# Cross attention on eight cores: maxima copied from 112 rows, value weights landed in one run, and a new order of all steps and banks

## The diff under test

- The transposed maxima `m_t` fill 112 partitions in place of 84: a fourth part of zeros, cleared once, is transposed with the three parts, `q_stack` has 112 rows in place of 108, and the load of the maxima writes 16 of them. The scores still read 108.
- The value weights of the image, object and other segments land in one run of 1280 elements per partition (`packed`) in place of the first 320 columns of each of four rows.
- The text tokens' buffers are laid out ahead of the image tokens', right behind the part under the first 10 pairs of probabilities, and `inv_stack`, `inv_part`, `inv_rest` and `den` stand ahead of the residual. The waits follow: the first denominators wait for all values but the last tile and no longer for the stored values, and the exponentials wait for a part of the values in two places.
- The order of all steps and the choice of all PSUM banks are new.

```diff
+VALUES_BEFORE = {FIRST_PAIRS: len(tiles_of(0, TXT)), 19: NVT - 1}
...
-LD_TXT = ((0, 4, 37, 32),)
-LD_WK = ((0, 10, 5, 14),)
-LD_WK_IP = ((23,),)
-LD_WQ = ((19,),)
-LD_IP = ((54,),)
-LD_SHIFT = ((564, 134),)
-LD_WV = ((60,),)
-LD_X = ((14,), (41,), (103,), (233,), (428,), (571,), (649,), (776,))
-V_STORE = ((346, 353, 484, 496, 595, 630, 680, 687, 697),)
-HI_TXT = ((39, 66, 141, 145),)
-FIRST_AT = ((73, 164, 176, 189),)
-IP_AT = ((212, 237, 298),)
-HI_WQ = ((98,),)
-HI_WK = ((42, 58, 78, 153),)
-V_AT = ((253, 280, 387, 422, 449, 476, 533, 572, 674),)
-V_COPY = ((292, 334, 430, 475, 479, 571, 591, 681, 693),)
-X_AT = ((71,), (157,), (292,), (394,), (505,), (633,), (755,), (940,))
-Q_AT = ((122, 131, 141), (202, 227, 271), (333, 344, 378), (439, 467, 494), (555, 594, 620), (686, 714, 744), (805, 910, 928), (1090, 1105, 1186))
-END = 1947
...
+LD_TXT = ((7, 17, 22, 38),)
+LD_WK = ((12, 17, 21, 30),)
+LD_WK_IP = ((26,),)
+LD_WQ = ((7,),)
+LD_IP = ((12,),)
+LD_SHIFT = ((256, 260),)
+LD_WV = ((58,),)
+LD_X = ((26,), (47,), (245,), (337,), (526,), (588,), (736,), (747,))
+V_STORE = ((322, 397, 403, 575, 582, 723, 730, 758, 776),)
+HI_TXT = ((70, 119, 134, 193),)
+FIRST_AT = ((116, 148, 174, 203),)
+IP_AT = ((218, 233, 249),)
+HI_WQ = ((87,),)
+HI_WK = ((105, 122, 130, 179),)
+V_AT = ((293, 311, 344, 448, 466, 502, 545, 580, 608),)
+V_COPY = ((317, 355, 363, 468, 506, 522, 627, 633, 772),)
+X_AT = ((183,), (295,), (450,), (531,), (632,), (711,), (851,), (1026,))
+Q_AT = ((265, 274, 283), (420, 429, 439), (483, 493, 520), (567, 598, 621), (667, 686, 700), (744, 775, 840), (884, 920, 988), (1120, 1129, 1250))
+END = 2005
...
 MAX_AT = (
-    (503, 508, 529, 551, 565), (590, 611, 615, 631, 643), (650, 655, 704, 739, 759), (821, 841, 848, 880, 905), (984, 1017, 1048, 1068, 1132),
...
+    (532, 536, 541, 562, 576), (656, 660, 714, 718, 753), (758, 762, 789, 800, 811), (903, 929, 934, 962, 967), (1054, 1079, 1083, 1088, 1116),
...
         x_lo = sb("x_lo", [P, NC - 1, S], F32R)
         q_part = sb("q_part", [M, QP, PARTS, NC, S], BF16)
         q_rest = sb("q_rest", [M, NC, S], F32)
-        q_stack = sb("q_stack", [NROW + SHIFT, R, SLOTS, S], BF16)
+        q_stack = sb("q_stack", [NROW + SHIFTED, R, SLOTS, S], BF16)
         k_blk = sb("k_blk", [M, PARTS, B, NC, NKEY], BF16)
         k_stack = sb("k_stack", [NROW + SHIFT, KR, PLACES, 2, NC, NKEY], BF16)
         m_sb = sb("m_sb", [P, R, 2, NSEG, SLOTS], F32)
         m_rest = sb("m_rest", [P, 2, NSEG * SLOTS], F32)
-        m_part = sb("m_part", [P, 2, PARTS, NSEG * SLOTS], BF16)
-        m_t = sb("m_t", [SHIFT * PLACES, NC, S], BF16)
+        m_part = sb("m_part", [P, 2, PARTS + 1, NSEG * SLOTS], BF16)
+        m_t = sb("m_t", [SHIFTED * PLACES, NC, S], BF16)
         with ExitStack() as early:
...
             used = 4 * (2 * KC * SLOTS * HD + 2 * TXT_HALF + SLOTS * HD + 2 * SMALL)
             esb("early_end", [P, (4 * FIRST_PAIRS * 2 * S - used) // 4], F32)
+            txt_hi = esb("txt_hi", [P, KC, TXT], F32R)
+            txt_land, txt_lo = split_in_place(early, "txt", [P, KC, TXT])
             ip_hi = esb("ip_hi", [P, KC, IPS], F32R)
             ip_land, ip_lo = split_in_place(early, "ip", [P, KC, IPS])
-            txt_hi = esb("txt_hi", [P, KC, TXT], F32R)
-            txt_land, txt_lo = split_in_place(early, "txt", [P, KC, TXT])
             wip_hi = esb("wip_hi", [P, KC, SLOTS * HD], F32R)
             wip_land, wip_lo = split_in_place(early, "wip", [P, KC, SLOTS * HD])
             wv_hi = esb("wv_hi", [P, KC, C], F32R)
...
             t_raw = esb("t_raw", [P, TR, S], F32)
         p_sb = sb("p_sb", [NKEY, RING, 2, S], F32)
+        inv_stack = sb("inv_stack", [NROW, HB, 4, S], BF16)
+        inv_part = sb("inv_part", [P, PARTS, S], BF16)
+        inv_rest = sb("inv_rest", [P, S], F32)
+        den = sb("den", [P, S], F32)
         xres = sb("xres", [P, HB, 2, C], F32)
         att_hi = sb("att_hi", [P, HB, NC, S], F32R)
         att_lo = sb("att_lo", [P, HB, NC, S], F32R)
         v_land = sb("v_land", [NKEY, 2, C], F32)
-        inv_stack = sb("inv_stack", [NROW, HB, 4, S], BF16)
-        inv_part = sb("inv_part", [P, PARTS, S], BF16)
-        inv_rest = sb("inv_rest", [P, S], F32)
-        den = sb("den", [P, S], F32)
         late_end = sb("late_end", [P, 192 + 1280 + S + TR * S], F32)
         banks = ctx.enter_context(nc.psum_tensor("banks", [P, 8, 512], F32))
...
             return banks[:, BANKS[name][b][x][at], :]
         def mt_bank(b):
-            return bank("turn", b, 0)[0:SHIFT * PLACES, 0:NC * S // 2].bitcast(BF16).rearrange("p (a q) -> p a q", a=NC)
+            return bank("turn", b, 0)[0:SHIFTED * PLACES, 0:NC * S // 2].bitcast(BF16).rearrange("p (a q) -> p a q", a=NC)
         def two_banks(b, a):
             first = BANKS["maxima"][b][a][0]
...
             return k_blk[:, part, b0:b0 + nb, c, at:at + n]
+        def packed(tensor):
+            return tensor[:, :, :].rearrange("p k c -> p (k c)")[:, 0:KC * C].rearrange("p (k c) -> p k c", k=KC)
+
         LAND = {
             "wq": wq_land[:, :, :], "ip": ip_land[:, :, :], "wip": wip_land[:, :, :], "late": txt_land[:, :, TXT_HALF:],
-            "wv": wv_land[:, :, :], "wvip": wip_land[:, :, 0:C], "wo": wo_land[:, :, :],
+            "wv": wv_land[:, :, :], "wvip": packed(wip_land), "wo": wo_land[:, :, :],
         }
         HIGH = {
             "wq": wq_hi[:, :, :], "ip": ip_hi[:, :, :], "wip": wip_hi[:, :, :], "late": txt_hi[:, :, TXT_HALF:],
-            "wv": wv_hi[:, :, :], "wvip": wip_hi[:, :, 0:C], "wo": wo_hi[:, :, :],
+            "wv": wv_hi[:, :, :], "wvip": packed(wip_hi), "wo": wo_hi[:, :, :],
         }
         LOW = {
             "wq": wq_lo[:, :, :], "ip": ip_lo[:, :, :], "wip": wip_lo[:, :, :], "late": txt_lo[:, :, TXT_HALF:],
-            "wv": wv_lo[:, :, :], "wvip": wip_lo[:, :, 0:C], "wo": wo_lo[:, :, :],
+            "wv": wv_lo[:, :, :], "wvip": packed(wip_lo), "wo": wo_lo[:, :, :],
         }
...
             def load_wv_ip(*_):
                 sp.wait_ge(k_proj, KT_SMALL)
-                load(sp, wip_land[:, :, 0:C], "wv3", load_in["wvip"])
+                load(sp, packed(wip_land), "wv3", load_in["wvip"])
             def load_wv_objects(*_):
                 sp.wait_ge(small_proj, 1)
-                load(sp, obj_land[:, :, 0:C], "wv1", load_in["vobj"])
+                load(sp, packed(obj_land), "wv1", load_in["vobj"])
             def load_wv_others(*_):
                 sp.wait_ge(small_proj, 1)
-                load(sp, oth_land[:, :, 0:C], "wv2", load_in["voth"])
+                load(sp, packed(oth_land), "wv2", load_in["voth"])
             def load_wo(*_):
                 load(sp, wo_land[:, :, :], "wo", load_in["wo"])
...
                             for land, row in ((obj_land, 0), (oth_land, SMALL)):
                                 at = 2 * SMALL * half + row
                                 last = nc.tensor.matmul(out[at:at + SMALL, 0:C // 2], small_tok[:, k, row:row + SMALL],
-                                                        land[:, k, half * C // 2:(half + 1) * C // 2], start=(k == 0), stop=(k == KC - 1),
+                                                        packed(land)[:, k, half * C // 2:(half + 1) * C // 2], start=(k == 0), stop=(k == KC - 1),
                                                         tile_position=(0, at), skip_group_check=True)
                     last.then_inc(v_proj, 1)
                     return
                 if s == 3:
                     pe.wait_ge(low["wvip"], 1)
                     product(out[0:n, 0:C], [lambda k, x=x: x[:, k, at:at + n] for x in (ip_hi, ip_lo)],
-                            [lambda k, w=w: w[:, k, 0:C] for w in (wip_hi, wip_lo)], range(KC), v_proj)
+                            [lambda k, w=w: packed(w)[:, k, :] for w in (wip_hi, wip_lo)], range(KC), v_proj)
                     return
                 pe.wait_ge(low["wv"], 1)
                 if at + n > TXT_HALF:
...
                 banks_free("turn", b, 0)
                 for third in range(NC):
                     for half in range(2):
-                        rows = m_part[:, half, :, :].rearrange("p a s -> p (a s)")[:, third:PARTS * NSEG * SLOTS:NC]
+                        rows = m_part[:, half, :, :].rearrange("p a s -> p (a s)")[:, third:(PARTS + 1) * NSEG * SLOTS:NC]
                         last = nc.tensor.transpose(mt_bank(b)[:, third, half * P:(half + 1) * P], rows, ident[:, :])
                 last.then_inc(mt_done, 1)
...
                     pe.wait_ge(m_in[i], 16 * (b // R + 1))
                 banks_free("scores", b, u)
                 for h in range(2):
-                    last = nc.tensor.matmul(pair("scores", b, u)[:, h, :], key_slot(b, 2 * u + h), q_stack[:, i, 2 * u + h, :], start=True, stop=True)
+                    last = nc.tensor.matmul(pair("scores", b, u)[:, h, :], key_slot(b, 2 * u + h), q_stack[0:NROW + SHIFT, i, 2 * u + h, :], start=True, stop=True)
                 last.then_inc(b_done, 1)
```

(149 more changed lines are left out.)

72 lines of the change are left out of this document (8 added, 64 removed), and 54 rows, old and new, of tables (EXPS, MAX_BANK, NORMALISE, NORMS).

## The computation

```python
B, S, C = (2, 1024, 320)
CA = 512
HEADS = 20
HD = C // HEADS
N_TXT, N_OBJ, N_OTH, N_IP = (77, 4, 4, 16)
...
q = _heads(hidden_states @ to_q_w)
h_txt = _sdpa(q, _heads(ehs_txt @ to_k_w), _heads(ehs_txt @ to_v_w))
h_obj = _sdpa(q, _heads(ehs_obj @ to_k_object_w), _heads(ehs_obj @ to_v_object_w))
h_oth = _sdpa(q, _heads(ehs_oth @ to_k_others_w), _heads(ehs_oth @ to_v_others_w))
h_ip = _sdpa(q, _heads(ehs_ip @ to_k_ip_w), _heads(ehs_ip @ to_v_ip_w))
out = _merge(h_txt) + SCALE_OBJ * _merge(h_obj) + SCALE_OTH * _merge(h_oth) + SCALE_IP * _merge(h_ip)
out = out @ to_out_w + to_out_b
out = (out + residual) / RESCALE
```

## Baseline

| | us |
|---|---|
| median of 3 runs | 211.91 |
| lowest, highest | 211.58, 216.46 |
| span of the profiled execution, slowest core | 208.8 |
| spans of the 8 cores | 204.8 to 208.8 |

### Profiler output for the unedited kernel

One profiled execution on the slowest core, in us unless ns is written; L12 is line 12 of the kernel. 1 busy time (PEld: TensorE's weight loads), 2 busy tenths in 40 slices (PEclk: granted clock), 3 DMA queues, 4 the chain that ended last, 5 costly groups with the idle time before them and its releaser, 6 DMA issues.

```text
span 208.8 us, 5135 instructions; the slowest of 8 cores (204.8 to 208.8 us)
## 1 busy us (share of the span) xinstructions
PE 182.7 (88%) x1906; PEld 149.8 (72%) x1906; DVE 149.3 (72%) x273; ACT 123.4 (59%) x301; POOL 106.5 (51%) x156
## 2 busy tenths in 40 slices
PE   0058999999998599899889999998999999999993
PEld 0048899799986479667856888775986975968563
DVE  0218356917598953457968999987999999479961
ACT  2255767687433617797887379694375774941430
POOL 0042575656484550437387759844145462348481
PEclk9999999999999959999999999999999999999999
DMA  5899976496753993985774650874761144022223
GB/s 113 235 333 326 304 239 177 93 293 180 232 164 73 286 250 88 211 243 151 211 184 141 156 152 25 183 229 98 199 192 65 36 125 155 13 91 67 106 61 126
DMA packets 26625, 34.48 MB, mean 165 GB/s; under 512 B 3416, under 2 KB 22608, under 8 KB 26576
## 3 DMA queue, kind: packets, MB, share of 16 engines
q1 hardware_dynamic: 25592, 31.57, 54.6%
q10 hardware_dynamic: 1008, 2.58, 3.9%
HBM read 15.55 MB, written 3.85 MB: 93 GB/s over the span
## 4 chain that ended last, share of the span: by engine, by line
PE 63%; ACT 7%; DMA 7%; DVE 7%; SPq 6%; issue 4%; POOL 3%; POOLq 0%; ACTq 0%
PE banks L823 9%; PE banks L849 7%; DMA x_sb<-in_x_last 7%; PE banks L812 7%; PE banks L836 7%; PE banks L667 6%; PE banks L787 6%; PE banks L758 4%; DVE p_sb L1087 4%; PE banks L762 3%; ACT p_sb L963 3%; PE banks L862 3%; SPq L580 3%; PE banks L865 3%; PE banks L760 2%
## 5 line engine op out<-in xcount | busy, mean ns | idle before, releaser
L1073 DVE TENSOR_REDUCE m_sb<-banks 128x8 f32<-128x616 f32 x80 | 45.9, 615 | 14.9 <-PE banks L787 14.9
L1087 DVE TENSOR_TENSOR p_sb<-banks,p_sb 120x512 f32<-120x512 f32 x80 | 49.6, 680 | 1.6 <-PE banks L836 1.5
L963 ACT ACTIVATE p_sb<-banks 120x512 f32<-120x512 f32 x80 | 44.0, 610 | 6.6 <-PE banks L812 5.7
L1159 POOL TENSOR_TENSOR att_lo<-t_raw,att_hi 128x256 fp32r<-128x256 f32 x24 | 17.4, 731 | 23.7 <-ACT t_raw L993 23.5
L787 PE MATMUL banks<-k_stack,q_stack 96*128 96x120 bf16 x320 | 23.1, 220 | 5.2 <-ACT q_rest L929 1.7
L1107 POOL TENSOR_TENSOR x_lo<-x_sb,x_hi 128x512 fp32r<-128x512 f32 x8 | 10.3, 1282 | 33.8 <-ACT x_hi L907 33.8
L787 PEld LDWEIGHTS banks<-k_stack,q_stack 96*128 96x128 bf16 x320 | 18.7, 100 | 10.6 <-issue 5.9
L812 PE MATMUL banks<-q_stack,k_stack 108*120 108x256 bf16 x160 | 25.6, 277 | 0.3
L758 PE MATMUL banks<-x_hi,wq_hi 128*112 128x256 f32 x72 | 21.3, 320 | 3.9 <-POOL x_hi L1110 3.9
L836 PE MATMUL banks<-inv_stack,bcast_sb 96*120 96x256 bf16 x160 | 24.6, 275 | 0.1
L1115 POOL TENSOR_TENSOR q_rest<-q_rest,q_part 112x256 f32<-112x256 f32 x24 | 16.4, 691 | 11.9 <-ACT q_rest L929 11.7
(11 more groups left out here) (100 smaller groups left out, 404.6 us busy)
## 6 DMA issues: line engine op xcount, KB each, us to landing
q_stack<-q_part SPq DMA_DIRECT2D x48, 168.0 KB, 3.4
xres<-in_x SPq DMA_DIRECT2D x8, 320.0 KB, 3.1
out<-xres SPq DMA_DIRECT2D x8, 320.0 KB, 3.2
x_sb<-in_x_t SPq DMA_DIRECT2D x8, 256.0 KB, 6.1
k_stack<-k_blk SPq DMA_DIRECT2D x24, 78.8 KB, 3.1
k_stack<-k_blk SPq DMA_DIRECT2D x12, 157.5 KB, 3.4
inv_stack<-inv_part SPq DMA_DIRECT2D x24, 64.0 KB, 2.4
q_stack<-m_t SPq DMA_DIRECT2D x8, 126.0 KB
```

The lines of the kernel that those rows point to most:

```text
L963: nc.scalar.activation(p_pair(n), pair("scores", b, u), ACT.Exp, scale=SCALE).then_inc(exp_done, 1)
L1073: nc.vector.tensor_reduce(dst(first, first + 1), src[:, :, :, at:at + n], AX.X, ALU.max)
L1087: nc.vector.tensor_tensor(p_pair(n), pair("spread", b, u), p_pair(n), ALU.mult).then_inc(p_done, 1)
```

## Measured

The kernel now needs 0.74% more time.

| | before | after |
|---|---|---|
| median | 212.81 us (22 runs) | 214.23 us (22 runs) |
| lowest | 211.22 us | 212.40 us |
| ratio to before | | 1.0074, 95% interval 1.0044 to 1.0103 |
| span of the profiled execution, slowest core | 208.8 us | 211.9 us |

The changed kernel is slower by 0.74%, some 1.6 us; 207.3 was forecast. The two profiled executions lie 3.1 us apart, more than the medians, so their difference is read for its place and not for its size.

A forecast was written before the change was run, and what follows sets the result against it. TensorE was taken to bound the kernel, so only its idle time and slow clock could move. The sum 211.9 - 4 (stall) - 1 (middle) + 0.5 (start) = 207.4 was given as 207.3 us, range 202.5 to 213.0.

The forecast's parts named there:

- One microsecond from small waits of the middle: Middle of the kernel: some small waits may go with the new PSUM banks, a gain of 1 us.
- Four microseconds back at 70 to 80 us: TensorE's stall at 70 to 80 us, blamed on the late x load: 4 of 5.1 us expected back.
- Half a microsecond at the start: Around 15 to 25 us: TensorE may have less to do as most text chunks load later, 0.5 us lost.
- The copy from 112 rows is worth little: Load of the maxima: the wider copy gains little by itself, as score matmuls waited 0.2 us, once, for it.
- The other side: Late text chunks cost some 5 us in the first 25 us, a stall comes elsewhere: 217 us; slower by over 2%, 0.08.

## Afterwards

### Why the prediction was wrong

The forecast was 207.3 us, 2% faster. The kernel became 0.74% slower (ratio 1.0074, 1.0044 to 1.0103), outside the range of 202.5 to 213.0.

**The main cause.** The new order removes a stall at 70 to 80 us and makes another, at 90 to 97 us, that is dearer. Between 85 and 110 us TensorE loses 8.4 us in the changed kernel and 4.0 in the old one (time passed less its matmuls at their full-clock intervals, median of eight cores). Every trace with the new order unaltered in that stretch shows 8.2 to 9.7, every one with the old order 4.0 to 5.1, also the one with all the new code (4.6). On core 5 TensorE waits there first for the fourth sequence's query rows (0.48 us), then for the third sequence's maxima (1.17 us), both loaded by a queue that issues without a break from 81.7 to 91 us. Then it runs on a granted clock at its lower level (3.4 us at half speed from 96.0 us in core 5, and so in six of the eight cores from 93 to 97 us on). The maxima are ready 0.8 us before their load is issued, and the load takes 5.8 us to land (medians of the eight cores). With other loads moved behind those of the maxima they were issued at once and landed in 3.8 us, and this pause vanished: 13.46 us of work at full clock from 85 to 100 us against 12.62 at 0.89. So what stands ahead of and beside these loads makes the pause, more by their slow landing than by the turn in the queue. But a pause of 5.43 us followed, until the loads of the first inverses had landed at 106.5 us, and that kernel took 1.0235 times the time of before (1.0072 to 1.0398). No edit brought the changed kernel below the old one, so the link from this pause to the whole 0.74% rests on the traces and not on a reversal.

**One microsecond from small waits of the middle: the step that missed most.** The prediction took 1 us off for waits that may go with the new banks, and priced nothing that the new order could bring there. The middle brought the pause above, +4.4 us from 85 to 110, and the part behind 110 us gave back 1.0 in the profiled executions: 3.4 us lost in place of 1 won.

**Four microseconds back at 70 to 80 us: the wait was the wrong one on most cores.** The prediction priced that stall at 5.1 us (2.55 idle, about 2.5 of slow clock), blamed the late load of x that ScalarE waits for, set the loads of the value weights aside as off the chain, and gave 4 back because x comes sooner. Moving the x load alone, in the old kernel, gave 0.9925 (0.9885 to 0.9966), 1.6 us. The price and the cause came from one core, the slowest. Of the eight, only it and one other waited behind x (1.66 and 1.06 us). On seven of eight the stall ended when the object segment's value weights landed, with up to 3.8 us of idle time before it, and with the x load moved up to 2.0 us of that wait stayed (medians 1.2 and 1.3). The packed weights did not shorten it: with all the new code under the old order it was 0.1 to 4.4 us. The slow clock differed too: four cores with 6.8 us at half speed, three with 3.4, one with none. The new order issues the load of these weights some 23 us sooner and loses that wait as well, but has a pause of its own at 66 to 68 us (1.27 and 0.42 us on core 5, and 3.4 us at half speed in six cores). From 60 to 85 us its loss falls by 1.6 us, from 8.5 to 6.9.

**Half a microsecond at the start.** The direction was right, the size too small. In the changed kernel 1.7 us more are lost by 60 us, as the last text chunk's weights stand behind 672 KB of image weights and TensorE begins on the chunk at 21.4 us. The granted clock falls to half for 3.4 us on four cores at 21.0 to 22.6 us, and on two its first record is only at 24.3 and 24.9 us; in the old kernel all are at full clock from 17.3 to 21.6 us on. With that chunk loaded first TensorE began on it at 19.9, no core fell back there, the loss by 60 us fell from 19.9 to 17.7 us, and the ratio from 1.0074 to 1.0039 (1.0000 to 1.0078). That is 0.7 us out of 2.2; by the traces the rest came back as a longer wait at 90 to 97 us (8.4 us lost from 85 to 110 became 9.7).

**The copy from 112 rows is worth little.** This held. The issue of one load of the maxima fell from 840 to 596 ns (median of eight on one core), and with all the new code under the old order the time was 1.0026 times before (0.9994 to 1.0058), level within its interval; it may hold a part of the slowdown. The Trainium skill, page "DMA: Bandwidth & Descriptors", section "Why a DMA increments its semaphore by 16 and not by 1", says that a copy is spread over the largest number of engines up to 16 that divides both outermost sizes. An estimate by that rule is 12 engines for 84 rows to 12, and 16 for 112 rows to 16. No run here shows the number of engines; what was measured is the shorter issue. Since these loads were hardly waited for before (0.2 us, once), it could not shorten the kernel.

**The other side was named.** The prediction's way to a slower kernel was a late start and a stall like the old one elsewhere, priced at 217 us with a chance of 0.08 for slower by over 2%. Both came, smaller. The fault was to count a removed stall as won without asking what the reordered queue carries 20 us later, and to read the stall from one core.

**What stays open.** The parts of the 1.6 us are not settled. The start's share is 0.35% by overlapping intervals, the new code's between -0.06 and 0.58%, and the remainder is put down to 85 to 110 us by the traces. Two attempts to test halves of the order by joining them at 110 us failed by the join itself (1.044 and 1.0232).

### What to carry to other kernels

Where one in-order queue issues nearly all the time (here 7 to 9 of every 10 us from 40 to 90 us), price a removed stall by what the queue does next: freeing TensorE early can just move it to the next load that isn't there. Take the cause and the size of a stall, and of the slow clock behind it, from all cores and not from the slowest alone: two waits that end within a microsecond or two change places from core to core. Where a row names no releaser, compare its start with the landing times of the loads that its step waits for. And to split a reordering into parts, make small moves inside one order; two orders joined in the middle measure the join.

### What was unexpected of the hardware

At the start TensorE's matmuls of 308 columns begin 0.26 us apart, and 0.14 us apart later, though the rows show a granted clock of 1.00 throughout. The traces have no record of the clock before 15.0 to 24.9 us, by core, in the changed kernel (17.3 to 21.6 in the old one), and the quick pace begins with that record; the 1.00 ahead of it stands for no record. At 0.50, from 96.0 us on core 5, matmuls of 256 columns are 0.21 us apart against 0.118 at 1.00, a ratio near that of 0.26 to 0.14, so the start looks like the lower level too. So the busy time there measures the clock as well as the work: on core 5 the first 20 us have 7.59 us for 27 matmuls in the changed kernel and 7.97 for 36 in the old one.

The granted clock showed a level between the two known ones. With the old order joined to the new, core 0:

```profile
30.00:39.00 9.00, 9.00 (x67) 7.75 (x66) 6.91 (x12) 6.15 (x17) 6.26 (x9) 0.81 0.64 145
39.00:48.00 9.00, 9.00 (x70) 9.00 (x69) 3.36 (x8) 7.32 (x18) 3.99 (x6) 1.00 0.81 223
```

TensorE is busy for all 9.00 us in both rows, at 0.81 and then at 1.00. Cores 0 to 3 had this level twice, for 8 to 12 us each time, and cores 4 to 7 never. With the new order joined to the old the same four cores had it once, for 6 to 10 us. The Trainium skill, page "TensorE: Matmul & The Clock Gate", section "Seeing it yourself", tells of a clock of 13/16 set for a whole die and held while the load lasts. The level of 0.81 on all four cores of one die agrees; that it is held does not, as the second row has the same load at 1.00.
